# A graph network in one pass over the nodes: tanh rows two steps ahead of their statistics, target rows carried along a chain, and five unused products per step in the first edge pass

## The chip, the cores and the metric

The kernel runs on one core of one Trainium2 chip. The time is that of the device, from the first to the last instruction, in microseconds, as the median of three runs of the same program. TensorE (PE) multiplies and transposes, VectorE (DVE) and ScalarE (ACT) work on rows, GpSimd (POOL) issues indirect transfers, SyncE (SP) issues plain ones. Each engine runs its own list of instructions in order, and semaphores join them.

## The reference

```python
def _layer(h, src, dst, norm, n_nodes, W, b, g, be):        # first network, twice
    h = h @ W
    msg = h[src] * norm[:, None]
    h = segment_sum(msg, dst) + b
    h = tanh(h)
    return layernorm(h) * g + be

def _L1_gnn_ref(h, edge_index, edge_attr, W_e, b_e, W_n, b_n):   # second network
    concat = [h[src], h[dst], edge_attr]
    gated = sigmoid(concat @ W_e + b_e) * softplus(concat @ W_n + b_n)
    return h + segment_sum(gated, dst) / clip(edge_count, 1)

h = relu(layernorm(x));  x = x + _L0_gnn_ref(h, ...)
h = relu(layernorm(x));  x = x + _L1_gnn_ref(h, ...)
```

x has 100,000 rows of 96 float32 numbers; there are 25,000 edges, sorted by target, and the first network adds a loop edge to each node. So only a node that is some edge's target needs anything but its own row. Layer norm takes the mean and the deviation over the 96 columns.

## The kernel before

Rows go through in units of 512: 128 partitions by G = 4 rows. The nodes are NU = 196 units, the edges EU = 49 units, each with its source rows and its target rows. One loop of steps (`run_steps`, partly unrolled, partly loops of four steps) carries all of it: step s works on node unit s, from step S1 = 28 on also on edge unit s - 28 (the first layer for edges), from S2 = 84 on also on edge unit s - 84 (the second layer for edges), and from S3 = 140 on it copies rows of the results for edges back into order (`gather3`, `load_overlay`, `store_overlay`). The steps before 28 also contain a search for the source rows (`fetch`, `find`, `count_even`, `count_odd`). After the steps there is a last pass over the edges for the second network (`step3`).

A node unit takes several steps, a little in each. In step t ACT computes `node_u`, the relu of the centred row (L878), as soon as DVE has written the variances `var_all` (L1419). DVE computes the reciprocal deviations of all rows of a step in one series (`rstds`, L1428 to L1441) and writes one more column into `node_u` (`deviation`, L1462). PE transposes `node_u` (`turn`, L1001), ACT copies the result from PSUM (`copy_ut`, L855), PE multiplies with the first weights (`product`, L1006, a matrix product of float32 as two instructions), and ACT takes the tanh `a1` (L860). In step t + 2 `a1` goes the same way through the second weights and becomes the tanh `a2`. DVE takes statistics (L1410) of all that is new at the head of a step, in `chain_stats`:

```python
u = t - 4 - c.late      # x1, the row with its residual
u = t - 3 - c.late      # a2, the second tanh
if (t - 2).within(n):   # a1, the first tanh; and ad, the tanh of targets
```

`late` is 0 for nodes and 1 for edges. So the second tanh of node unit t - 2, which ACT writes at the end of step t, is read by DVE at the head of step t + 1. After the series DVE writes `node_z` (`scaled`, L1487), `node_x` (`apply_x1`, L1498), ACT writes `node_h` (`relu_x1`, L867), DVE adds both into `node_o` (`add_out`, L1508), and SP stores it.

In the first edge pass each step also has a source row chain like that of the nodes (`edge_u`, `edge_a`, `edge_h`) and a target chain: ACT writes `ud` (L884), DVE forms the messages `msg` (L1616), their running sums along equal targets, `sums` (`sum_link`, L1519), and with them `bd` (`target_sum`, L1580), PE transposes and multiplies `bd`, and ACT takes its tanh `ad`. All of this is in one step: ACT's `edge_u`, DVE's `msg` and `bd`, PE's product of `bd`, ACT's `ad`. The order of ACT's list within a step is: relus of the node rows, the edge rows and the target rows, the search, the node copies, `node_h`, the node tanhs, the edge copies, the edge tanhs, `ad`, `edge_h`.

In the steps from S3 on POOL gathers, for each edge unit, four times 128 target rows and four times 128 source rows out of `h_dst` (`gather3`, L654). SP loads `hs` ahead of it and stores both back.

SP's list in a step is: load of the next node unit, store of node unit s - 6 (waits for `s_o`), the stores of the edge passes, the loads of the second edge pass, the copies from S3 on.

Of the kernel before, what the change touches and what calls it, by code (L numbers as in the profile page):

```python
# [37 lines left out]
P = 128  # L38
N, D = 100000, 96
E, DE = 25000, 64  # L40
G = 4
# [24 lines left out]
STATS = NU + 4  # L66
# [106 lines left out]
def build(nc, x, src, dst, edge_attr, W0, b0, g0, be0, W1, b1, g1, be1, W_e, b_e, W_n, b_n, out):  # L173
    with ExitStack() as ctx:
# [61 lines left out]
        part_i = sb("part_i", [P, P], I32)  # L236
        part = sb("part", [P, P])
        cols = sb("cols", [P, 16])
        first_row = sb("first_row", [P, P])
# [6 lines left out]
        diff = sb("diff", [P, P])  # L246
# [3 lines left out]
        fac = sb("fac", [P, T, 5])  # L250
        fac_fix = sb("fac_fix", [P, 5])
# [19 lines left out]
        class Chain:  # L271


            def __init__(self, name, step0, columns, sets):
# [4 lines left out]
                self.a2 = ring(name + "_a2", D, 2 if name == "node" else R) if name != "e2" else edge.a1[:, :, :, 0:D]  # L279
                self.late = 1 if name == "edge" else 0  # L280
                self.x1 = ring(name + "_x1") if name != "e2" else edge.x1
                self.h = ring(name + "_h", D, 4)
                self.o = ring(name + "_o") if name != "edge" else None
# [36 lines left out]
        ud = sb("ud", [P, G, D])  # L320
# [5 lines left out]
        fct = sb("fct", [P, 2, G, 5])  # L326
# [9 lines left out]
        fct2 = sb("fct2", [P, 2, G, 5])  # L336
# [3 lines left out]
        fct3 = sb("fct3", [P, 2, G, 5])  # L340
# [23 lines left out]
        ut = sb("ut", [P, 4, P * G])  # L364
        TPS = [ctx.enter_context(nc.psum_tensor(f"tp{k}", [P, P * G], F32)) for k in range(4)]
# [51 lines left out]
        hd3_got = ring_sems("hd3_got")  # L417
# [9 lines left out]
        s_sum3, s_fct3, s_res3 = s_sum.again(G * EU), s_fct.again(EU + 1), s_bd.again(EU + 1)  # L427
        s_outfix = s_ends.again(48)
# [19 lines left out]
        def _(sp):  # L448
# [69 lines left out]
            def store_node(u):  # L518
                if u.within(NU):
# [4 lines left out]
                    sp.dma_start(node_rows(out, u), node.o[:, u.slot]).then_inc(node.o_stored[u.slot], 16)  # L524
# [41 lines left out]

            def store_overlay(u):
                if u.within(EU):
                    sp.wait_ge(hd3_got[u.slot], hd3_got.upto(u, 16 * G))
                    sp.dma_start(edge_rows(hd_tab, u), hd3[:, u.slot]).then_inc(back[u.slot], 16)  # L570
                    sp.wait_ge(hs3_laid[u.slot], hs3_laid.upto(u, 16 * G))
                    sp.dma_start(edge_rows(h_src, u), hs3[:, u.slot, :, 0:D]).then_inc(back[u.slot], 16)
# [16 lines left out]
            def step(s):  # L589
# [4 lines left out]
                store(sum_tab[0], sums, sum_stored, a, EU, s_sum, G)  # L594
                store(x_dst, xd, xd_stored, a, EU + 1, s_bd)
                store(z_src, edge.a1, zs_stored, a - 2, EU, edge.s_a1_std)
                store(z_dst, ad, zd_stored, a - 2, EU + 1, s_zd)
# [6 lines left out]
                load_overlay(c + 1)  # L604

# [38 lines left out]
        def _(pool):  # L644
# [128 lines left out]
            def step(s):  # L773
# [3 lines left out]
                if a.number == EU:  # L777
# [1066 lines left out]
```

## Time and profile before

| | |
|---|---|
| median of three runs | 3075.44 us (3074.29 to 3075.82) |
| the profiled execution | 3081.34 us, its span 3079.5 us |
| PE busy | 65% of the span, mean granted clock 0.58 |
| DVE busy | 77% |
| ACT busy | 64% |
| POOL busy | 45% |
| DMA | 322.7 MB, 105 GB/s on average |

The durations in the profile are of one execution. The granted clock is TensorE's, as a share of 2.4 GHz: 0.5 is 1.2 GHz. Spans overlap within an engine, as one instruction may begin before the last has ended.

### The profile page before, as it was taken

The page shows a single profiled execution, that of the slowest core. Times are in us where ns is not written, and L with a number is a line of the kernel's source. Part 1 is how long each engine was busy: PE and PEld are TensorE (multiplying, and loading weights), DVE is VectorE, ACT ScalarE, POOL GpSimd, SP SyncE. Part 2 cuts the span into 40 slices and gives each one's busy share as a digit, 9 for nine tenths or more (in the row PEclk, how much of TensorE's full clock was granted, in tenths as well). Part 3 has the DMA queues.
Part 4 walks back from the last instruction along what each step waited for, and adds up shares of the span by engine and source line. Part 5 has one row for each costly group of instructions (what it writes and reads, how often), then busy time and mean ns, then how long its engine had stood idle before and what let it go on. Part 6 is the DMA issues. An engine that isn't in the chain of part 4 may idle for free.

```text
span 3079.5 us, 48254 instructions
## 1 busy us (share of the span) xinstructions
PE 1992.1 (65%) x8861; PEld 1788.3 (58%) x8861; DVE 2363.7 (77%) x10550; ACT 1985.2 (64%) x6192; POOL 1393.3 (45%) x1723
## 2 busy tenths in 40 slices
PE   3777477777777777566666666545544455468885
PEld 2666477766767776455555555444444444457674
DVE  6999788888888888689999999855555555556664
ACT  2888477787777777666666666655554555457775
POOL 0000445545544552034334444147777776026665
PEclk9887555555555555555555555555555555578887
DMA  4222233333333332234433443324444443046663
GB/s 155 81 85 70 56 84 101 107 95 110 98 93 93 105 103 85 71 93 128 128 120 115 127 127 115 95 68 112 109 111 105 103 111 98 29 123 167 159 161 98
DMA packets 393454, 322.74 MB, mean 105 GB/s; under 512 B 247698, under 2 KB 377517, under 8 KB 393121
## 3 DMA queue, kind: packets, MB, share of 16 engines
q1 hardware_dynamic: 355477, 278.95, 30.8%
q0 software_dynamic: 37792, 42.06, 6.7%
q14 instruction: 159, 1.30, 0.1%
q8 instruction: 26, 0.43, 0.1%
HBM read 182.09 MB, written 161.61 MB: 112 GB/s over the span
## 4 chain that ended last, share of the span: by engine, by line
PE 37%; DVE 32%; ACT 21%; issue 8%; SPq 0%; DVEq 0%; DMA 0%; POOL 0%; ACTq 0%; POOLq 0%
PE q L1006 24%; PE tp L1001 9%; DVE bn_all L1410 8%; ACT node_a L860 3%; DVE node_z L1487 3%; DVE sums L1519 2%; ACT node_u L878 2%; DVE power L1437 2%; ACT edge_h L867 2%; DVE node_o L1508 2%; ACT edge_u L878 2%; ACT ud L884 2%; PE q L1128 1%; DVE edge_x L1498 1%; DVE e_u L1702 1%
## 5 line engine op out<-in xcount | busy, mean ns | idle before, releaser
L1001 PE MATMUL tp<-ident,node_u 128*97 128x128 f32 x784 | 213.8, 423 | 838.1 <-DVE node_u L1462 543.5
L1001 PEld LDWEIGHTS tp<-ident,node_u 128*97 128x97 f32 x784 | 152.9, 259 | 883.3 <-issue 544.5
L855 ACT COPY ut<-tp 97x512 f32<-97x512 f32 (+1 forms) x590 | 339.8, 592 | 462.7 <-PE tp L1001 453.9
L1006 PE MATMUL q<-w,ut 97*128 97x96 f32 x2354 | 571.4, 421 | 62.5 <-ACT ut L855 53.1
L1006 PEld LDWEIGHTS q<-w,ut 97*128 97x128 f32 x2354 | 503.8, 316 | 130.6 <-ACT ut L855 107.8
L1410 DVE BATCH_NORM_STATS2 bn_all<-node_a 128x6 f32<-128x192 f32 x784 | 223.7, 348 | 357.3 <-ACT node_a L860 357.3
L860 ACT ACTIVATE node_a<-q,rstd_all 128x96 f32<-128x96 f32 x1568 | 400.9, 344 | 138.9 <-PE q L1006 138.7
L1006 PE MATMUL q<-w1n,ut 97*128 97x96 f32 x1960 | 448.0, 407 | 2.6 <-ACT ut L855 2.6
L1006 PEld LDWEIGHTS q<-w1n,ut 97*128 97x128 f32 x1960 | 428.7, 320 | 3.9 <-ACT ut L855 3.9
L878 ACT ACTIVATE node_u<-node_x,nmean_all 128x96 f32<-128x96 f32 x784 | 229.3, 369 | 196.9 <-DVE var_all L1419 196.6
L654 POOL DMA_INDIRECT zs<-z_dst,ixr x196 | 248.1, 1266 | 156.4 <-DMA zs<-z_src 92.1
L867 ACT ACTIVATE node_h<-node_x,node_nb,rstd_all 128x96 f32<-128x96 f32 x784 | 304.0, 470 | 6.2 <-DVE node_nb L1467 6.2
L670 POOL TENSOR_TENSOR idle<-idle 128x1 f32<-128x1 f32 x236 | 49.2, 208 | 534.3 <-DMA zs<-z_src 253.2
L654 POOL DMA_INDIRECT edge_x<-in_x_dram,ixr x196 | 212.2, 1082 | 105.7 <-issue 61.1
L659 POOL DMA_INDIRECT out_dram<-res,ixr x196 | 202.1, 1031 | 106.8 <-issue 65.8
L1410 DVE BATCH_NORM_STATS2 bn_all<-node_x 128x6 f32<-128x192 f32 x784 | 224.5, 347 | 26.9 <-issue 26.7
L1487 DVE SCALAR_TENSOR_TENSOR node_z<-node_a,nmean_all,g1b 128x96 f32<-128x96 f32 x784 | 243.6, 311 | 0.0
L654 POOL DMA_INDIRECT xd<-h_dst,ixr x196 | 201.4, 1028 | 78.7 <-issue 71.5
L654 POOL DMA_INDIRECT hs<-h_dst,ixr x196 | 203.7, 1039 | 64.6 <-issue 51.7
L654 POOL DMA_INDIRECT xd<-in_x_dram,ixr x196 | 200.1, 1021 | 53.6 <-issue 53.6
L1001 PE MATMUL tp<-ident,node_a 128*97 128x128 f32 x784 | 198.1, 404 | 11.2 <-DVE node_a L1570 11.2
L1498 DVE SCALAR_TENSOR_TENSOR node_x<-node_z,rstd_all,node_x 128x96 f32<-128x96 f32 x784 | 196.4, 311 | 0.0
(274 smaller groups left out, 4535.8 us busy)
## 6 DMA issues: line engine op xcount, KB each, us to landing
node_x<-in_x_dram SPq DMA_DIRECT2D x196, 192.0 KB, 2.5
out_dram<-node_o SPq DMA_DIRECT2D x196, 192.0 KB, 2.5
sum_tab<-sums SPq DMA_DIRECT2D x98, 192.0 KB, 1.9
hs<-h_src SPq DMA_DIRECT2D x98, 192.0 KB, 3.6
xd<-src_rows SPq DMA_DIRECT2D x25, 512.0 KB, 3.8
z_src<-edge_a SPq DMA_DIRECT2D x49, 196.0 KB, 2.5
z_dst<-ad SPq DMA_DIRECT2D x49, 196.0 KB, 2.6
zs<-z_src SPq DMA_DIRECT2D x49, 196.0 KB, 3.8
```

The costliest lines, as they stand in the source:

```text
L654: pool.indirect_dma_start(out=to, out_offset=None, in_=table, in_offset=bass.IndirectOffsetOnAxis(ap=index, axis=0), bounds_check=bound, o ...
L659: pool.indirect_dma_start(out=table, out_offset=bass.IndirectOffsetOnAxis(ap=index, axis=0), in_=rows, in_offset=None, bounds_check=bound, ...
L855: nc.scalar.copy(ut[0:n, k, :], TPS[k][0:n, :]).then_inc(ready.sem, 1)
L860: i = nc.scalar.activation(to[:, g, :], qv(k, g), ACT.Tanh, scale=scale[:, g:g + 1])
L867: i = nc.scalar.activation(c.h[:, u.slot, g, :], c.x1[:, u.slot, g, :], ACT.Relu, bias=c.nb[:, t.c % 2, g:g + 1], scale=c.rstd[k][:, t.c % ...
L878: i = nc.scalar.activation(c.u[:, w, g, 0:D], c.x[:, t.slot, g, :], ACT.Relu, bias=c.nmean[0][:, w, g:g + 1])
L884: i = nc.scalar.activation(ud[:, g, :], xd[:, t.slot, g, :], ACT.Relu, bias=c.nmean[0][:, w, 2 * G + g:2 * G + g + 1])
L1001: i = pe.transpose(TPS[k][0:n, g * P:(g + 1) * P], rows[:, g, :], ident[:, :])
L1006: i = pe.matmul(qv(k, g), ut[0:w.shape[0], k, g * P:(g + 1) * P], w[:, :], start=True, stop=True)
L1410: i = dve.bn_stats(bn_all[:, o:o + 2, :].rearrange("p g k -> p (g k)"), tiles[:, g:g + 2, :].rearrange("p g d -> p d g"))
L1487: i = dve.scalar_tensor_tensor(out=c.z[:, g, :], in0=c.a2[:, u.c % c.a2.shape[1], g, :], scalar=c.nmean[b][:, w, o + g:o + g + 1], in1=g1b ...
L1498: i = dve.scalar_tensor_tensor(out=c.x1[:, u.slot, g, :], in0=c.z[:, g, :], scalar=c.rstd[b][:, w, o + g:o + g + 1], in1=c.x1[:, u.slot, g ...
```

## The change

1. Lags. The statistics of the node's `a2` are taken at t - 4 and of `x1` at t - 5 (before t - 3 and t - 4), the later parts of a node unit move back by a step with it, and `node_o` is added and stored at s - 6. In the first edge pass `msg`, `sums`, `bd` and `ad` of edge unit t are worked on a step later, in step t + 1, and the statistics of `ad` at t - 3. STATS grows by one step. `node_h` and `node_o` have two slots in place of four, the tanh `a2` four in place of two.
2. Order in `rstds`: `add_out` comes first, `add_be1` for unit s - 2 last; the copy `x1` may be overwritten only when `add_out` has read it.
3. Carried target rows. In the second edge pass two factors make the row `e_h` zero for an edge that isn't the last of its target (`hide_mean`, `hide_rows` in place of `neg_mean`). From S3 on SP loads the rows of `h_dst` plainly, from the last unit to the first (`load_rows`), and DVE carries each target's row backward over its edges (`hold_link`), one link after each of the four rows of `node_x` (`node_rows_and_hold`). The four gathers of target rows a step in `gather3` are gone. One gather and one scatter of 128 rows are added once.
4. In steps 28 to 76 PE begins each step with five products of 97x128x512 whose result nothing reads (`busy`).
5. The set-up computes two more factors and shares buffers.

```diff
@@ chain_stats
-                u = t - 4 - c.late
+                u = t - 5
                 if u.within(n):
                     dve.wait_ge(c.s_x1.sem, c.s_x1.upto(u))
                     i = tile_stats(a + G, c.x1[:, u.slot], G)
-                u = t - 3 - c.late
+                u = t - 4
                 if u.within(n):
                     dve.wait_ge(c.s_a2.sem, c.s_a2.upto(u))
...
-                if e1 and (t - 2).within(n + 1):
+                if e1 and (t - 3).within(n + 1):
@@ rstds
-                w, u = s.c % 2, s - 3
+                w, u = s.c % 2, s - 4
                 series(s, 0)
+                if (s - S2 - 3).within(EU + 1):
+                    hide_mean(s - S2 - 3, w)
+                if (s - 6).within(NU):
+                    add_out(node, s - 6)
                 for g in range(G):
+                    series(s, 1 + g)
                     if beside:
                         scaled(node, u, 1, G, w, g)
-                    series(s, 1 + g)
-                if (u + 1).within(NU):
-                    add_be1(node, u + 1)
                 series(s, 5)
-                if (u - 2).within(NU):
-                    add_out(node, u - 2)
+                if (s - 2).within(NU):
+                    add_be1(node, s - 2)
                 series(s, 6)
@@ edge_apply, k = t - 1
+                if k.within(n):
+                    dve.wait_ge(s_coef.sem, s_coef.upto(k))
+                    dve.wait_ge(c.s_relu.sem, c.s_relu.upto(k))
+                    dve.tensor_tensor(msg[:], c.u[:, k.c % 2, :, 0:D], ...
...
                     for g in range(G):
-                        sum_link(sums, fct, msg, t, g, s_sum)
+                        sum_link(sums, fct, msg, k, g, s_sum)
@@ new on DVE
+            def hold_link(u, g):
+                if u.number == 0 and g == G - 1:
+                    return
+                if u.number != 0 or g != G - 2:
+                    dve.wait_ge(s_hold.sem, s_hold.at(u.times(G, G - 2 - g)))
+                after = hd3[:, u.slot, g + 1, :] if g < G - 1 else hd3[:, (u - 1).slot, 0, :]
+                dve.scalar_tensor_tensor(out=hd3[:, u.slot, g, :], in0=after, scalar=fct3[:, u.c % 2, g, 6:7],
+                                         in1=hd3[:, u.slot, g, :], op0=ALU.mult, op1=ALU.add
+                                         ).then_inc(s_hold.sem, 1)
@@ new on SP
+            def load_rows(u):
...
+                    sp.dma_start(hd3[:, u.slot, 0:n, :], h_dst[0:ES, :].rearrange("(p t) d -> p t d", p=P)
+                                 [:, bass.ds(u.times(-G, T - G), n), :]).then_inc(rows_in[u.slot], 16)
@@ gather3 on POOL
-                before_dmas(6, u)
-                for g in range(G):
-                    gather(hd3[:, u.slot, g, :], h_dst, ixr[:, u.slot, g, 3:4], ROWS - 1, hd3_got[u.slot])
@@ chain on ACT and PE
-                if c is edge and t.within(n + 1):
-                    copy_ut(k, DA, s_udt, s_utd, t)
-                if c is node and (t - 4).within(n):
+                if c is edge and (t - 1).within(n + 1):
+                    copy_ut(k, DA, s_udt, s_utd, t - 1)
+                if c is node and (t - 5).within(n):
...
+                d = t - 1
+                if c is edge and d.within(n + 1):
+                    m = 1 if d.number == n else G
+                    pe.wait_ge(s_bd.sem, s_bd.upto(d))
+                    turn(bd[:, d.c % 2], k, DA, s_udt, m)
@@ new on PE
+            def busy(s):
+                if (s - 1).exists:
+                    pe.wait_ge(node.s_ut1.sem, node.s_ut1.upto(s - 1))
+                for _ in range(5):
+                    pe.matmul(TPS[0][:, :], ident[0:DA, :], ut[0:DA, 0, :], start=True, stop=True)
+
             def step(s):
+                if (s - S1).within(EU):
+                    busy(s)
                 chain(node, 0, s, NU)
```

## Rows read from the trace of the kernel before

**Rows 1.** Busy time by stretch; after POOL the clock, the DMA share and GB/s:

```profile
64.00:253.00 189.00, 135.90 (x704) 126.00 (x705) 171.63 (x848) 152.71 (x623) 12.41 (x72) 0.82 0.27 84
562.90:1240.10 677.20, 511.83 (x2257) 471.35 (x2257) 568.81 (x2622) 515.46 (x1695) 319.39 (x388) 0.52 0.34 97
1390.80:1928.10 537.30, 345.61 (x1440) 303.13 (x1440) 520.26 (x2322) 345.36 (x1082) 229.82 (x238) 0.50 0.40 122
2052.70:2618.50 565.80, 277.31 (x1200) 258.42 (x1200) 324.61 (x1502) 286.12 (x900) 418.20 (x505) 0.50 0.42 105
```

**Rows 2.** The instruction that occurs once a step, in two stretches:

```profile
L1419 DVE TENSOR_SCALAR var_all<-bn_all x49: 177/314/414, 384.3 to 1245.7; 128x40 f32<-128x40 f32 x49
...
L1419 DVE TENSOR_SCALAR var_all<-bn_all x59: 173/180/408, 2030.2 to 2685.9; 128x40 f32<-128x40 f32 x59
```

**Rows 3.** DVE's wait in the last node stretch, 2052.7 to 2618.5 us:

```profile
DVE bn_all L1410 <- ACT node_a L860: 236.0, 50, 4.7
```

**Rows 4.** Timeline of one step of the last node stretch:

```profile
2404.44 0.25 POOL L806 COPY ixr<-idx 128x20 int32 x1
...
2406.64 1.14 PE L1001 MATMUL tp<-ident,node_u 128*97 128x128 f32 x4 [5.75 <-DVE node_u L1462]
...
2412.28 1.03 ACT L860 ACTIVATE node_a<-q,rstd_all 128x96 f32<-128x96 f32 x4 [0.68 <-PE q L1006]
2413.35 1.15 DVE L1410 BATCH_NORM_STATS2 bn_all<-node_a 128x6 f32<-128x192 f32 x4 [4.73 <-ACT node_a L860]
...
2414.85 1.17 ACT L878 ACTIVATE node_u<-node_x,nmean_all 128x96 f32<-128x96 f32 x4 [1.53 <-DVE var_all L1419]
...
2415.87 0.21 POOL L806 COPY ixr<-idx 128x20 int32 x1
```

**Rows 5.** Waits of the first edge pass, 562 to 1240 us:

```profile
DVE msg L1616 <- ACT edge_u L878: 71.1, 35, 2.6
```

**Rows 6.** One step of the first edge pass: ACT, then PE, then DVE:

```profile
1016.85 1.06 ACT L855 COPY ut<-tp 97x512 f32<-97x512 f32 x2
...
1021.31 1.03 ACT L860 ACTIVATE node_a<-q,rstd_all 128x96 f32<-128x96 f32 x4 [0.73 <-PE q L1006]
1022.22 1.33 ACT L855 COPY ut<-tp 97x512 f32<-97x512 f32 x2
...
1029.55 1.03 ACT L860 ACTIVATE ad<-q,fct 128x96 f32<-128x96 f32 x4 [1.01 <-PE q L1006]
...
1017.48 2.02 PE L1006 MATMUL q<-w,ut 97*128 97x96 f32 x8 [0.57 <-ACT ut L855]
...
1033.11 1.17 PE L1001 MATMUL tp<-ident,node_u 128*97 128x128 f32 x4 [3.66 <-ACT node_u L878]
...
1017.09 0.32 DVE L1519 SCALAR_TENSOR_TENSOR sums<-sums,fct,msg 128x96 f32<-128x96 f32 x1
1017.33 0.31 DVE L1487 SCALAR_TENSOR_TENSOR edge_z<-edge_a,nmean_all,g1b 128x96 f32<-128x96 f32 x1
...
1031.50 0.15 DVE L1467 TENSOR_TENSOR edge_nb<-nmean_all,rstd_all 128x4 f32<-128x4 f32 x1
```

**Rows 7.** Timeline of PE in the last pass over the edges:

```profile
2811.34 0.49 PE L1128 MATMUL q<-wa,ut 128*128 128x192 f32 x2
...
2812.09 0.85 PE L1128 MATMUL q<-wa,ut 128*128 128x192 f32 x2
2812.73 0.85 PE L1129 MATMUL q<-wb,ut 128*128 128x192 f32 x2
```

**Rows 8.** Two stretches of the search, columns as in rows 1:

```profile
197.30:200.70 3.40, 3.40 (x12) 3.40 (x12) 1.95 (x10) 1.41 (x6) 0.00 (x0) 0.50 0.03 9
200.70:207.50 6.80, 4.35 (x32) 3.69 (x30) 6.77 (x35) 6.80 (x29) 0.20 (x1) 1.00 0.30 73
```

**Rows 9.** Waits of the search, 64 to 253 us:

```profile
DVE bn_all L1410 <- ACT node_a L860: 15.6, 18, 2.2
```

**Rows 10.** Waits of the second edge pass, 1390.8 to 1928.1 us:

```profile
DVE bn_all L1410 <- issue: 11.3, 9, 1.3
```

More of the change, by code:

```diff
@@ L364, in build @@
         ut = sb("ut", [P, 4, P * G])
+        part, first_row, diff = (ut[:, 1, k * P:(k + 1) * P] for k in range(3))
+        part_i = ut[:, 1, 3 * P:4 * P].bitcast(I32)
         TPS = [ctx.enter_context(nc.psum_tensor(f"tp{k}", [P, P * G], F32)) for k in range(4)]
@@ L565, in load_overlay @@
                     sp.dma_start(hs3[:, u.slot, :, 0:D], edge_rows(h_src, u)).then_inc(hs3_loaded[u.slot], 16)
+            def load_rows(u):
+                if u.number == -1:
+                    for slot in range(R):
+                        sp.wait_ge(hd_stored[slot], hd_stored.all(slot, EU + 1))
+                    sp.dma_start(ends[:, 0, 0:D], h_dst[FIX:FIX + P, :]).then_inc(s_rows_out.sem, 16)
+                if u.within(EU):
+                    if u.number == 0:
+                        sp.wait_ge(s_ends.sem, 64)
+                    if (u - R).exists:
+                        sp.wait_ge(back[(u - R).slot], back.upto(u - R, 32))
+                    n = G - 1 if u.number == 0 else G
+                    sp.dma_start(hd3[:, u.slot, 0:n, :], h_dst[0:ES, :].rearrange("(p t) d -> p t d", p=P)
+                                 [:, bass.ds(u.times(-G, T - G), n), :]).then_inc(rows_in[u.slot], 16)
             def store_overlay(u):
                 if u.within(EU):
-                    sp.wait_ge(hd3_got[u.slot], hd3_got.upto(u, 16 * G))
-                    sp.dma_start(edge_rows(hd_tab, u), hd3[:, u.slot]).then_inc(back[u.slot], 16)
+                    sp.wait_ge(s_hold.sem, s_hold.at(u.times(G, G - 1)))
+                    sp.dma_start(hd_tab[0:ES, :].rearrange("(p t) d -> p t d", p=P)[:, bass.ds(u.times(-G, T - G), G), :],
+                                 hd3[:, u.slot]).then_inc(back[u.slot], 16)
                     sp.wait_ge(hs3_laid[u.slot], hs3_laid.upto(u, 16 * G))
@@ L876, in relu_x @@
                     act.wait_ge(s_var.sem, s_var.upto(t + c.step0))
+                    if c is edge and (t - 2).exists:
+                        act.wait_ge(s_msg.sem, s_msg.upto(t - 2))
                     for g in range(G):
@@ L1056, in chain @@
                     product(k, w0, c.s_q1)
-                if c is edge and t.within(n + 1):
-                    m = 1 if t.number == n else G
-                    pe.wait_ge(s_bd.sem, s_bd.upto(t))
-                    turn(bd[:, w], k, DA, s_udt, m)
+                d = t - 1
+                if c is edge and d.within(n + 1):
+                    m = 1 if d.number == n else G
+                    pe.wait_ge(s_bd.sem, s_bd.upto(d))
+                    turn(bd[:, d.c % 2], k, DA, s_udt, m)
                 if (t - 2).within(n):
@@ new lines, in hold_factors, with node_rows_and_hold @@
+            def hold_factors(u):
+                if u.within(EU):
+                    dve.tensor_copy(fct3[:, u.c % 2], fac[:, bass.ds(u.times(-G, T - G), G), :]).then_inc(s_cont.sem, 1)
+            def node_rows_and_hold(t, u, w):
+                c, v = node, t - 4
+                dve.wait_ge(c.s_z.sem, c.s_z.upto(v))
+                dve.wait_ge(c.s_xb.sem, c.s_xb.upto(v))
+                dve.wait_ge(s_cont.sem, s_cont.upto(u))
+                dve.wait_ge(rows_in[u.slot], rows_in.upto(u))
+                for g in range(G):
+                    i = residual_row(c, v, 1, G, w, g)
+                    if g == G - 1:
+                        i.then_inc(c.s_x1.sem, 1)
+                    hold_link(u, G - 1 - g)
```

238 lines of the change are left out of this document (131 added, 107 removed).

## The prediction

> **What bounds the kernel now.** I read the page first, then busy time and clock by stretch [rows 1] and the pace of the steps from the one instruction that occurs once in each, `var_all` [rows 2], then in each stretch the waits, and at last one step of the timeline. The reader should see four different limits.
>
> - Last node stretch (steps 134 to 195): 58 gaps between 2030.2 and 2685.9 us give 11.30 us a step [rows 2], yet no engine but POOL is busy over 60% [rows 1]. DVE waits 236 us in 50 steps for `node_a` from ACT [rows 3]. It is a ring: DVE gives `node_u`, PE turns and multiplies, ACT writes the second tanh, and DVE takes its statistics of that tanh at the head of the very next step.
> - First edge pass (steps 28 to 76): 48 gaps give 17.95 us [rows 2], at a granted clock of 0.52 [rows 1], nearly all the time the lower level, 1.2 GHz. DVE waits 71.1 us in 35 steps for `edge_u` [rows 5]. The ring is PE, ACT, PE: the `ad` product, its tanh, `edge_h`, the `node_u` of the next step [rows 6].
> - Second edge pass (84 to 133): DVE is busy 97% [rows 1] and its one listed wait is "issue", 11.3 us in 9 times [rows 10]: the jump of its loop, 1.26 us once in four steps. DVE is the limit.
> - Search (0 to 27): DVE is busy 91% [rows 1] and waits 15.6 us in 18 steps for `node_a` [rows 9].
>
> **Last node stretch, worked out.** The new order takes statistics of the second tanh two steps later, so the wait is gone, and three candidates are next.
> DVE: of the 11.30 us 4.73 are the wait [rows 2, 4]; 6.57 is work. Added: four links of the carried target rows, woven among the four `node_x` rows. No such row exists; the nearest is the chain of `sums` woven with `edge_z`, an instruction every 0.24 us though each lasts 0.31 [rows 6], so 0.95, and one copy of factors, 0.1. That makes 7.6, plus the jump, 1.26/4 = 0.3 [rows 10]: 7.9 us.
> PE and ACT: the turn of `node_u` starts at 2406.64, the second tanh ends at 2412.28 + 1.03 = 2413.31, after it ACT needs its 1.17 us of `node_u` for the next step, whose turn waits for it [rows 4]: 6.67 + 1.17 = 7.84, with two semaphores 7.95.
> POOL: eight gathers and two small copies fill 2404.44 to 2415.87, 11.4 us [rows 4], so POOL would be the limit if it kept them. Four go (with the idle instruction ahead of them nearly half, 5.4), 6.0 stay. In their place SP issues one plain load a step; SP then has six transfers a step at some 0.6 us, 3.6 us, and waits only for semaphores given a step earlier or early in this step. The new load is issued some 7 us before DVE wants it plus what is left of a step, so I cost it at nothing; if that cover fails, DVE stands in front of the links with all of the next statistics behind it.
> Two rings of 7.9 and 7.95 jostle; I take 8.1. Ends: 7.7 (jump hidden, semaphores free) and 8.8 (0.7 of late rows). 61 steps x (11.3 - 8.1) = **-195 us** (-220 to -153).
>
> **First edge pass, worked out.** Lagging the message, `bd` and `ad` by a step takes DVE's wait away. Its own work is 568.8/677.2 of a step, 15.1, with the jump 15.5 us [rows 1, 10]. But the PE and ACT ring does not contain DVE's wait and stays: `ad` tanh at 1029.55, `node_u` turn at 1033.11, 3.6 us later; copies, `node_h`, two tanhs until the copy of the edge turn at 1022.22, 5.4 us after the first at 1016.85; from the end of that copy, 1022.8, 6.7 us of three products and a turn until the `ad` tanh [rows 6]. So the lag alone gives nothing here while the clock is at 1.2 GHz. What changes the ring are the five products.
> Their price: no row has 512 columns. Products of 192 columns come as pairs of instructions: from 2812.09 to the next pair at 2812.73 is 0.64 us, so 1.67 ns a column and instruction; that is at 1.2 GHz, as the pair itself takes 0.85 there and 0.49 a moment before, at 2.4 [rows 7]. I take half, 0.83 ns, for the upper level. Five products are ten instructions of 512 columns, 4.3 us at 2.4 GHz and 8.5 us at 1.2. The upper bound adds the fixed part that short products show, (2.02/8 - 96 x 1.67 ns) = 0.09 each [rows 6]: 9.4.
> They stand in the 3.6 us in which PE idles, and ACT isn't ready to copy until 5.6 us after the last product, because its edge relus stand ahead of the copy. So a burst of 4.3 is hidden, with the turn behind it; one of 8.5 is not.
> The clock: in the search, 3.4 us of PE without a gap at 0.50 were followed by 6.8 us at 1.00 in which PE was busy 4.35 [rows 8], and the mean over such steps is 0.82 [rows 1]. So I expect a burst that begins at 1.2 GHz to end at 2.4, a little under the middle of its two prices, 6.0 us, with the node turns and products behind it at 2.4. Then PE has only the edge turns to do while ACT runs `node_h` and two tanhs, 3.5 us, so the clock may fall again in there. Ring: burst 6.0, first turn 0.65 (somewhat over half of the 1.17 at 1.2 GHz [rows 6]), ACT from the first copy to the edge copy 5.0 (5.9 now, from 1016.85 to 1022.8, less the 0.7 and 0.2 that it waits for products at 1.2 [rows 6]), edge products 6.7 at 1.2 GHz or half of it, 3.3, at 2.4; with a third to a half of that gain 5.0 to 5.6. The sum is 16.7 to 17.3; I take 17.2. 49 x (17.95 - 17.2) = **-37 us**. Ends: all at 2.4 GHz, the ring is 4.3 + 0.65 + 5.0 + 3.3 = 13.3 and DVE's 15.5 binds: -120. Edge products wholly at 1.2: 18.3: +17.
>
> **The rest.** Search: 15.6/18 = 0.87 us a step is the most to win; the search's own products, copies and counts are close behind (DVE is at 91%), so 0.55 x 25 = **-14** (-22 to 0). Tail of the edge chain, steps 77 to 84, node steps with a dwindling edge part, where I give the change 1.9 of the 3.2 us that it saves in the last stretch, in 7 steps: **-13**. Second edge pass: two more small operations a step on the engine that binds, each like `edge_nb`, 0.15 us long, of which 0.07 overlaps, as in the woven links [rows 6]: 49 x 0.16 = **+8** (0 to +15, without the overlap). Six more set-up operations on DVE ahead of the edge pass, +1; one more step of draining the pipeline, +5, and half of it may hide behind the stores. Last pass over the edges (2709 us on): untouched.
> Sum: -195 - 37 - 14 - 13 + 8 + 1 + 5 = -245. The profiled execution took 3081.3 us (span 3079.5, 1.9 around it), the median of the runs is 3075.4; the sum is 8% of either, so I subtract it from the median: **2831 us** (2836 for the profile).
>
> **Rivals.**
> 1. The clock is back at 1.2 GHz before the edge products in each step. For: PE idles some 3 us there, and the whole pass as it is, PE busy 76% in gaps and pieces, has 0.52 [rows 1]. Against: the 6.8 us at 1.00 with a third idle [rows 8]. Then the edge pass is at 18.3: 2831 + 54 = 2885 us. The Trainium skill, TensorE: Matmul & The Clock Gate, "Loop structure matters more than you think", states that products which stand in a loop with a wait before each are left at the low clock. By that rule this would be the outcome; the trace's search steps agree only in part, as their clock goes up and down within a step.
> 2. The burst is caught by a clock that is still up, and DVE's 15.5 us binds: 2831 - 83 = 2748 us. For: in the search the clock is up 0.82 of the time [rows 1]; against: its bursts come every 10 to 11 us, here they would be 16 apart.
> 3. The last node stretch finds another limit near 10 us: plain row loads late (SP's queue holds them behind the waits for `s_o`, `s_hold`, `back`), or DMA, whose share goes from 0.42 at 11.3 us towards 0.55 [rows 1]. 61 x 1.9 more: 2947 us.
> 4. The lag doesn't free the last stretch at all (a further ring of 11.3 us, such as through the reused `node_h` or `node_o` slots, now two instead of four): 2831 + 195 = 3026 us.
> 5. Slower than before: the burst never lifts the clock. Then it is 8.5 to 9.4 us in front of the node turn, ACT starts to copy at 9.7 to 10.6 after the last product instead of 5.6, and the step is 22.0 to 23.0. It decides from 17.95 + 208/49 = 22.2 us on; at 23.0 it is +247 - 208: 3115 us. Against it: the stretch without a gap in [rows 8] was followed by the upper level.
>
> **Numbers.** Forecast 0.40 (own range 2795 to 2870), rival 1 0.20, rival 2 0.14, rival 3 0.14, rival 4 0.05, rival 5 0.04, others (both 1 and 3, small ones) 0.03. The range for 8 in 10 reaches rivals 1 and 2 and nearly 3: 2745 to 2935. Faster by over 0.2% (which is about what a measurement of this kernel can tell) 0.94, within it 0.01, slower 0.05.
>
> **What the new profile would show.** In the last node stretch: `var_all` 8.1 us apart, no wait of DVE for `node_a`, PE's turn waiting for ACT's `node_u`, POOL idle in a quarter of the time. In the edge pass: steps of 17.2, the clock near 0.75, burst instructions that begin near 0.85 us and end at 0.43, DVE waiting no more for `edge_u`. In the second edge pass 0.16 us more a step. I would be wrong first of all if the clock in the edge pass stayed under 0.6 or over 0.9, and next if the last stretch had DVE waiting for loads.

## The result and the profile after

The changed kernel takes 2697.65 us (median of 4 runs, 2693.63 to 2703.09), the kernel before 3075.26 beside it: a ratio of 0.8774, 95% interval 0.8756 to 0.8791. That is 133 us below the forecast of 2831, and 47 us below the range given for 8 in 10 (2745 to 2935). The profiled execution took 2700.2 us (span 2698.4), 381 us less than the profiled one of before.

The difference by stretch, read from the starts of `var_all`, which occurs once in each step:

| stretch (steps) | before, us | after, us | difference | predicted |
|---|---|---|---|---|
| first `var_all` to step 30 | 339.4 | 314.4 | -25.0 | -14 |
| first edge pass (30 to 77) | 842.1 | 714.9 | **-127.2** | **-37** |
| tail of the edge chain (77 to 85) | 100.6 | 86.5 | -14.1 | -13 |
| second edge pass (85 to 133) | 640.8 | 644.2 | +3.4 | +8 |
| last node stretch with its entry (133 to 196) | 718.2 | 502.5 | -215.7 | -195 |
| set-up, drain, last pass | | | -2.4 | +6 |

Three terms are more than 10 us off, all on the same side; the first edge pass is two thirds of the error, the last node stretch and the search are the rest of it. Busy time by stretch, of the kernel after; after POOL the granted clock, the DMA share and GB/s (search, first edge pass, second, last node stretch, as in [rows 1]):

```profile
67.00:296.00 229.00, 175.88 (x929) 163.34 (x928) 223.17 (x1111) 202.76 (x824) 15.34 (x88) 0.82 0.25 83
374.00:1064.00 690.00, 552.75 (x3194) 408.47 (x3193) 671.72 (x3164) 600.83 (x2040) 450.80 (x481) 0.96 0.39 115
...
1160.00:1803.00 643.00, 415.23 (x1737) 365.48 (x1736) 624.13 (x2858) 411.80 (x1289) 265.99 (x277) 0.50 0.38 120
1890.00:2260.00 370.00, 263.39 (x1138) 244.16 (x1139) 359.56 (x1662) 265.75 (x854) 213.37 (x269) 0.50 0.57 157
```

Against [rows 1] the clock of the first edge pass went from 0.52 to 0.96, not to the 0.75 that was forecast (over 0.9 was the prediction's own first sign of being wrong); in the last stretch DVE went from 57% to 97% busy with the clock still at 0.50. The pace, the rows that answer to [rows 2]: 47 gaps of the first edge pass (15.2 us) and 49 of the last node stretch (7.81 us):

```profile
L1459 DVE TENSOR_SCALAR var_all<-bn_all x48: 177/181/192, 358.5 to 1073.4; 128x40 f32<-128x40 f32 x48
...
L1459 DVE TENSOR_SCALAR var_all<-bn_all x50: 173/181/412, 1878.5 to 2261.4; 128x40 f32<-128x40 f32 x50
```

The first edge pass on PE, the answer to [rows 6], one step from burst to burst:

```profile
803.74 1.10 PE L1028 MATMUL q<-w,ut 97*128 97x96 f32 x8 [0.84 <-ACT edge_a L877]
...
804.68 4.48 PE L1115 MATMUL tp<-ut,ident 97*128 97x512 f32 x10
...
809.00 0.60 PE L1023 MATMUL tp<-ident,node_u 128*97 128x128 f32 x4
...
809.43 0.60 PE L1023 MATMUL tp<-ident,node_a 128*97 128x128 f32 x4
...
811.09 1.13 PE L1028 MATMUL q<-w,ut 97*128 97x96 f32 x8 [1.05 <-ACT ut L872]
...
815.30 1.13 PE L1028 MATMUL q<-w,ut 97*128 97x96 f32 x8 [1.31 <-ACT ut L872]
...
818.58 1.10 PE L1028 MATMUL q<-w,ut 97*128 97x96 f32 x8 [0.84 <-ACT edge_a L877]
...
819.52 2.77 PE L1115 MATMUL tp<-ut,ident 97*128 97x512 f32 x6
```

Every duration is the one at 2.4 GHz: four turns in 0.60 where [rows 6] have 1.17, eight products in 1.1 where they have 2.02. Ten burst instructions take 4.32 us (804.68 to 809.00), so 0.43 each. (The last row holds only the first six of its ten; the window ends there.) The 3.66 us of idle time ahead of the `node_u` turn [rows 6] are gone: the burst stands in them. What is left of idle time is 1.05, 1.31 and 0.84. Through 804 to 819 DVE has no wait at all, and its period is 14.8 to 14.9; its longest wait in 400 us is this one (us in total, times, longest):

```profile
DVE edge_x L1532 <- ACT edge_h L884: 4.9, 8, 0.9
```

Most gaps between steps are 14.9; now and then there is a pair of about 15.3 and 15.9, because the clock does fall, from 410 us on once in 61 to 106 us, and a burst begins at 1.2 GHz:

```profile
406.19 1.37 PE L1028 MATMUL q<-w1n,ut 97*128 97x96 f32 x8
408.05 1.99 PE L1028 MATMUL q<-w,ut 97*128 97x96 f32 x8 [0.50 <-ACT edge_a L877]
409.84 6.33 PE L1115 MATMUL tp<-ut,ident 97*128 97x512 f32 x10
416.00 0.60 PE L1023 MATMUL tp<-ident,node_u 128*97 128x128 f32 x4
```

This burst is what I had expected of every step: begun at 1.2 GHz, 6.2 us to the next turn (6.0 forecast), 2.4 GHz behind it. Behind the first three steps of the pass it happens in 8 of 46.

The last node stretch, the answer to [rows 4]:

```profile
2000.83 1.17 PE L1023 MATMUL tp<-ident,node_u 128*97 128x128 f32 x4 [2.23 <-ACT node_u L898]
...
2006.50 1.04 ACT L877 ACTIVATE node_a<-q,rstd_all 128x96 f32<-128x96 f32 x4 [0.68 <-PE q L1028]
...
2007.41 1.17 ACT L898 ACTIVATE node_u<-node_x,nmean_all 128x96 f32<-128x96 f32 x4
```

and its waits, 1890 to 2260 us:

```profile
PE tp L1023 <- ACT node_u L898: 107.3, 48, 2.3
...
POOL idle L687 <- DMA hs<-h_src: 66.7, 40, 3.1
...
DVE node_o L1598 <- ACT node_h L884: 2.7, 13, 0.3
```

The turn starts at 2000.83 and again at 2008.63, 7.80 us later: turn, copy, products, second tanh, `node_u`, turn, the ring that was added up to 7.84. The 236 us in which DVE waited for `node_a` [rows 3] are gone, and POOL, with four gathers left, now waits for its input.

### The profile page after: what moved, and what is told of

The parts are those of the page before. It is cut to its first block, busy times and chain, and to the rows that moved or that the text cites. A ratio compares the mean times of both kernels' runs of the same rounds, so it can differ in the third digit from the quotient of the medians.

```text
span 2698.4 us, 49663 instructions
## 1 busy us (share of the span) xinstructions
PE 1927.9 (71%) x9351; PEld 1616.7 (60%) x9351; DVE 2405.2 (89%) x10909; ACT 1960.5 (73%) x6192; POOL 1234.0 (46%) x1489
## 4 chain that ended last, share of the span: by engine, by line
DVE 33%; ACT 28%; PE 27%; issue 9%; DMA 1%; SPq 1%; DVEq 0%; POOL 0%; ACTq 0%; POOLq 0%
PE q L1028 14%; DVE bn_all L1450 7%; PE tp L1023 7%; ACT node_a L877 5%; ACT node_u L898 4%; ACT node_h L884 3%; ACT ut L872 3%; PE tp L1115 3%; DVE sums L1609 3%; DVE node_x L1559 2%; ACT edge_h L884 2%; ACT edge_a L877 2%; DVE edge_x L1559 2%; DVE e_u L1795 2%; PE q L1162 2%
## 5 line engine op out<-in xcount | busy, mean ns | idle before, releaser
L1028 PE MATMUL q<-w,ut 97*128 97x96 f32 x2354 | 457.5, 356 | 169.5 <-ACT ut L872 130.3
L1028 PEld LDWEIGHTS q<-w,ut 97*128 97x128 f32 x2354 | 399.8, 257 | 224.2 <-ACT ut L872 177.9
L1023 PE MATMUL tp<-ident,node_u 128*97 128x128 f32 x784 | 188.8, 383 | 421.9 <-ACT node_u L898 299.2
L1023 PEld LDWEIGHTS tp<-ident,node_u 128*97 128x97 f32 x784 | 140.5, 233 | 480.8 <-ACT node_u L898 341.8
L1028 PE MATMUL q<-w1n,ut 97*128 97x96 f32 x1960 | 373.3, 355 | 1.8 <-ACT ut L872 1.8
L1028 PEld LDWEIGHTS q<-w1n,ut 97*128 97x128 f32 x1960 | 352.4, 269 | 3.1 <-ACT ut L872 3.1
L671 POOL DMA_INDIRECT edge_x<-in_x_dram,ixr x196 | 256.9, 1311 | 89.2 <-issue 68.2
L1115 PE MATMUL tp<-ut,ident 97*128 97x512 f32 x490 | 242.3, 646 | 0.0
L1450 DVE BATCH_NORM_STATS2 bn_all<-node_x 128x6 f32<-128x192 f32 x784 | 225.4, 350 | 11.7 <-issue 11.4
L1559 DVE SCALAR_TENSOR_TENSOR node_x<-node_z,rstd_all,node_x 128x96 f32<-128x96 f32 x784 | 208.7, 313 | 0.3 <-issue 0.2
L1609 DVE SCALAR_TENSOR_TENSOR sums<-sums,fct,msg 128x96 f32<-128x96 f32 (+1 forms) x585 | 184.7, 316 | 9.2
```

Source lines behind the costliest of these rows:

```text
L671: pool.indirect_dma_start(out=to, out_offset=None, in_=table, in_offset=bass.IndirectOffsetOnAxis(ap=index, axis=0), bounds_check=bound, o ...
L1023: i = pe.transpose(TPS[k][0:n, g * P:(g + 1) * P], rows[:, g, :], ident[:, :])
L1028: i = pe.matmul(qv(k, g), ut[0:w.shape[0], k, g * P:(g + 1) * P], w[:, :], start=True, stop=True)
L1115: pe.matmul(TPS[0][:, :], ident[0:DA, :], ut[0:DA, 0, :], start=True, stop=True)
L1450: i = dve.bn_stats(bn_all[:, o:o + 2, :].rearrange("p g k -> p (g k)"), tiles[:, g:g + 2, :].rearrange("p g d -> p d g"))
L1559: return dve.scalar_tensor_tensor(out=c.x1[:, u.slot, g, :], in0=c.z[:, g, :], scalar=c.rstd[b][:, w, o + g:o + g + 1], in1=c.x1[:, u.slot ...
```

## The experiments

The two halves of the change were taken apart first, then the number and the place of the unused products, then the two parts of what frees the last stretch. The step of the first edge pass is given as the mean over steps 30 to 77. The totals are from four sessions, in which the kernel before had medians of 3062.5 to 3076.8 us; small differences between kernels are therefore read from the steps and not from the totals.

**The lag without the products.**

```
 def step(s):
-    if (s - S1).within(EU):
-        busy(s)
     chain(node, 0, s, NU)
```

> The changed kernel without the five unused products; all lags and carried rows stay. Theory of the prediction (the PE and ACT ring holds the edge pass while the clock is low, so the lag alone wins nothing there): edge pass at about 18.0 us a step and granted clock about 0.5, last node stretch unchanged at 7.8; 49 x (18.0 - 14.9) = +150 us on the changed kernel, some 2850 us. Rival (the lag is what shortens the edge pass, and the products are of little account): steps of 15 to 16 us, 2700 to 2750 us.

Measured: 2825.8 us (ratio to before 0.918, 0.915 to 0.921). The pace (47 gaps, 17.8 us) and the busy time with the clock:

```profile
L1457 DVE TENSOR_SCALAR var_all<-bn_all x48: 176/179/225, 356.6 to 1194.8; 128x40 f32<-128x40 f32 x48
```

```profile
450.00:850.00 400.00, 306.62 (x1320) 282.48 (x1320) 328.50 (x1540) 301.09 (x989) 207.94 (x242) 0.50 0.34 98
```

PE, with the old idle time ahead of the turn:

```profile
700.38 1.99 PE L1028 MATMUL q<-w,ut 97*128 97x96 f32 x8
706.04 1.17 PE L1023 MATMUL tp<-ident,node_u 128*97 128x128 f32 x4 [3.66 <-ACT node_u L898]
```

The lag alone gives the first edge pass nothing (17.92 to 17.83): DVE has lost its wait, and the PE and ACT ring, which does not contain it, goes on at 1.2 GHz. That part of the prediction held. The other stretches stay within 3.5 us of the changed kernel's. The total is 24 us under the 2850 expected, because the changed kernel's mean step is 15.2 us and not the 14.9 that was put in.

**The products without the lag**, at the head of steps 28 to 76 of the kernel before.

```
+def busy(s):
+    if (s - 1).exists:
+        pe.wait_ge(node.s_ut1.sem, node.s_ut1.upto(s - 1))
+    for _ in range(5):
+        pe.matmul(TPS[0][:, :], ident[0:DA, :], ut[0:DA, 0, :], start=True, stop=True)
 def step(s):
+    if (s - S1).within(EU):
+        busy(s)
```

> The kernel before with five unused 97x128x512 products at the head of each step of the first edge pass, and nothing else: no lag, no carried rows. If the products alone keep the clock up and the lag is of little account, edge pass at 15 to 15.5 us a step, clock over 0.9, total 3075 - 49 x 2.7 = about 2940 us. If both are needed (the burst covers the low clock, but DVE still waits for edge_u, which comes behind the copies and tanhs of the same step): 16 to 17.5 us a step, 2980 to 3055 us. If the clock falls again without the lag: burst of 8.6 us ahead of the node turn, 20 us or more a step, over 3170 us.

Measured: 2970.2 us (0.965, 0.960 to 0.969), steps of 15.67.

```profile
400.00:1130.00 730.00, 588.96 (x3264) 433.51 (x3264) 692.83 (x3248) 619.32 (x2087) 452.72 (x481) 0.93 0.39 111
```

This lies between the two theories. So of the 2.7 us a step, the products alone give 2.25, the lag 0.09 alone and 0.46 on top of them. Between 450 and 850 us DVE's wait for `edge_u`, 41.4 us in the same window of the kernel before (71 over the longer one of [rows 5]), is down to 3.2 with no lag: it had been a consequence of the low clock. The lag's share comes from steps that no longer slip (single ones of 16.5 to 19 here).

**How many products.** Three kernels with one, two and three, one with six, one with eight; the edit is the number in `range(5)`.

> The changed kernel with one unused product (two instructions of 512 columns, 0.9 us at 2.4 GHz, 1.7 at 1.2) instead of five at the head of an edge step. If PE must run a long unbroken stretch in each step for the clock to stay up: clock 0.5 and 17.8 us a step as with none, 2825 us. If the clock, once up, is held by the step's own work with a little help: 14.9 to 15.2 us, 2700 us.

> The changed kernel with two unused products (1.7 us at 2.4 GHz, 3.4 at 1.2). Long stretch needed: between, 17 to 17.8 us a step and 2800 us. Little help is enough: 14.9 to 15.2 and 2700 us.

> The changed kernel with three unused products (2.6 us at 2.4 GHz, 5.2 at 1.2). If DVE's own work is the limit of the edge step with five products, and three hold the clock too: 14.9 to 15.2 us a step, clock over 0.9, 2698 us within 10. If three don't hold it: 17 us or more, 2790 us or more.

> The changed kernel with eight unused products (6.9 us at 2.4 GHz instead of 4.3). DVE's own work as the limit with a PE and ACT ring of 14.0 us close behind it: the ring grows by 2.6 to 16.6 less what is hidden in the 3.6 us in which PE idles; a burst of 6.9 does not fit, so 15.5 to 16.6 us a step, 2730 to 2780 us. If the ring has more room than I think: 14.9, 2698 us.

> The changed kernel with six unused products instead of five (5.2 us at 2.4 GHz instead of 4.3). The ring of PE and ACT with five is 14.0 and DVE holds 14.9; with six the ring is 14.9. If the falls of the clock with five (granted 0.96) cost what is above 14.9 (15.2 on average) and six end them: 15.0, 2690 us. If DVE's jumps and the ring's 14.9 jostle: 15.4 to 15.6, 2710 to 2720 us.

| products | total, us | us a step | clock, 450 to 850 us | PE busy there | PE idle ahead of the `node_u` turn, us |
|---|---|---|---|---|---|
| 0 | 2825.8 | 17.83 | 0.50 | 77% | 3.66 |
| 1 | 2830.3 | 18.01 | 0.50 | 86% | 1.90 |
| 2 | 2791.8 | 17.11 | 0.61 | 88% | 0.19 at 1.2 GHz, 1.91 at 2.4 |
| 3 | 2743.0 | 16.14 | 0.77 | 83% | 0 at 1.2 GHz, 1.05 at 2.4 |
| 5 | 2697.65 | 15.21 | 0.96 | 80% | 0 |
| 6 | 2715.5 | 15.44 | 0.97 | 85% | 0 |
| 8 | 2793.7 | 17.24 | 0.97 | 86% | 0 |

One and two products came out as the first theory of each had it, three between its two, eight above its range (2730 to 2780), six in the range of its second theory.

(The kernel with six also ran six instead of three rounds of a small iteration on DVE ahead of the pass; the steps 26 to 30 are 5.6 us longer for it, and its step time is not touched.) PE's busy share does not tell the clock: 86% goes with 0.50 and with 0.97. Nor does the length of its work without a gap: with one product PE runs from 705.57 to 719.29 us, 13.7 us, without one and stays at 1.2 GHz. Up to five the clock rises; behind it the burst itself is the price. With eight two steps in three take 16.6 (the others are pairs of 17.5 and 18.4 at a fall of the clock), which is the PE and ACT ring, 14.06 us with five where DVE is ahead (bursts start at 380.88 and 394.94), plus three products of 0.86. With six the ring is 14.9, level with DVE, and each fall of the clock costs a pair of 15.7 and 16.7 instead of 15.3 and 15.9.

With two, steps of 16.0 and 18.2 alternate for the most part. At 1.2 GHz the two products nearly fill the idle time ahead of the turn, and the clock rises behind it; at 2.4 GHz they are over earlier, the idle time is back, and the clock falls:

```profile
701.90 1.17 PE L1023 MATMUL tp<-ident,node_u 128*97 128x128 f32 x4 [0.19 <-ACT node_u L898]
...
717.91 0.68 PE L1023 MATMUL tp<-ident,node_u 128*97 128x128 f32 x4 [1.91 <-ACT node_u L898]
```

With three the clock goes up and down too, and PE's timeline shows where:

```profile
665.25 2.77 PE L1115 MATMUL tp<-ut,ident 97*128 97x512 f32 x6
669.07 0.68 PE L1023 MATMUL tp<-ident,node_u 128*97 128x128 f32 x4 [1.05 <-ACT node_u L898]
669.59 0.60 PE L1023 MATMUL tp<-ident,node_a 128*97 128x128 f32 x4
671.67 1.13 PE L1028 MATMUL q<-w,ut 97*128 97x96 f32 x8 [1.48 <-ACT ut L872]
672.63 1.72 PE L1028 MATMUL q<-w1n,ut 97*128 97x96 f32 x8
674.14 1.06 PE L1023 MATMUL tp<-ident,edge_u 128*97 128x128 f32 x4
```

The burst is over 1.05 us before `node_u` is there, a second gap of 1.48 follows, and the clock falls in the products behind it (0.60 for a turn, then 1.06).

**The same number, spread out.** Three at the head, one ahead of the edge product, one ahead of the target product; and the same with four at the head.

```
     turn(c.a1[:, (t - 2).slot, :, 0:DA], k + 1, DA, c.s_tp2)
+if c is edge and t.within(n):
+    pe.matmul(TPS[0][:, :], ident[0:DA, :], ut[0:DA, 0, :], start=True, stop=True)
 if t.within(n):
     pe.wait_ge(c.s_ut1.sem, c.s_ut1.upto(t))
...
+if c is edge and t.within(n):
+    pe.matmul(TPS[0][:, :], ident[0:DA, :], ut[0:DA, 0, :], start=True, stop=True)
 if c is edge and d.within(n + 1):
     pe.wait_ge(s_utd.sem, s_utd.upto(d))
```

> The changed kernel with the same five unused products a step, but in three places of the edge step: three at the head, one ahead of the edge product, one ahead of the target product, where PE idles 1.3 and 0.8 us. Theory A (what keeps the clock up is how much PE has to do in a step, wherever it stands): clock about 0.96 as with five at the head, steps 14.9 to 15.2, total 2698 us within 8. Theory B (it takes one unbroken stretch; three give 2.6 us only): as with three, clock about 0.77, steps alternate between 14.9 and 17 to 18, 2743 us or more.

> The changed kernel with six unused products a step: four at the head, one ahead of the edge product, one ahead of the target product. Theory A (amount a step): the clock is up at least as much as with five, and the ring of PE and ACT doesn't grow as it did with six at the head (that step went to 15.4 with pairs of 15.7 and 16.7 us): 14.9 to 15.1, 2690 to 2698 us. Theory B (unbroken stretch): the four at the head decide, clock 0.85 to 0.9, steps of 15.5 to 15.8, about 2720 us.

Measured: 2775.5 us for five in three places, 16.8 us a step over the whole pass, from the tenth step on 17.1 each time; 2708.2 us for six, 15.45 a step, clock 0.92. PE with five spread out:

```profile
708.16 2.77 PE L1119 MATMUL tp<-ut,ident 97*128 97x512 f32 x6
711.98 0.68 PE L1023 MATMUL tp<-ident,node_u 128*97 128x128 f32 x4 [1.05 <-ACT node_u L898]
712.49 0.60 PE L1023 MATMUL tp<-ident,node_a 128*97 128x128 f32 x4
714.57 2.02 PE L1028 MATMUL q<-w,ut 97*128 97x96 f32 x8 [1.48 <-ACT ut L872]
716.38 1.91 PE L1028 MATMUL q<-w1n,ut 97*128 97x96 f32 x8
718.09 1.06 PE L1023 MATMUL tp<-ident,edge_u 128*97 128x128 f32 x4
```

Theory A, the amount a step, fell: the same ten instructions give 17.1 instead of 14.9. Theory B has the total ("2743 us or more") and nearly the clock (0.80 measured), but not the steps, which do not alternate. It is worse than three alone (2743), as the product ahead of the edge product begins at 1.2 GHz in each step (719.80, 1.48 us for its two instructions) and lies on the ring. Six spread out came between the two theories. It has four products at the head, and its idle time ahead of the turn is nearly gone:

```profile
718.05 0.68 PE L1023 MATMUL tp<-ident,node_u 128*97 128x128 f32 x4 [0.20 <-ACT node_u L898]
...
720.64 1.13 PE L1028 MATMUL q<-w,ut 97*128 97x96 f32 x8 [1.47 <-ACT ut L872]
```

What three and three-and-two have in common, and five at the head does not, is the pair of gaps, 1.05 and 1.48 us, on the two sides of the node turns. So it is shown that the place counts, and not the number alone. Over all these kernels the clock follows the gap ahead of the `node_u` turn at 2.4 GHz: 1.91 us with 0.61, 1.05 with 0.77 and 0.80, 0.20 with 0.92, none with 0.96 and 0.97. What is not shown is which side of it acts. The length of the burst at the head and the idle time behind it change together in every one of them; a kernel with the gap filled by something else than products, or with the burst and the gap both there, was not run.

**Is DVE the limit now?** One more DVE instruction of 0.55 us a step.

```
 dve.tensor_tensor(msg[:], c.u[:, k.c % 2, :, 0:D],
                   coef[:, k.c % 2, 0, :].unsqueeze(2).broadcast_to([P, G, D]), ALU.mult)
+dve.tensor_tensor(msg2[:, :, 0:D], c.u[:, k.c % 2, :, 0:D],
+                  coef[:, k.c % 2, 0, :].unsqueeze(2).broadcast_to([P, G, D]), ALU.mult
```

> The changed kernel with one more DVE instruction of 0.55 us in each step of the first edge pass: the message product written a second time, into a buffer that nobody reads. If DVE's own work is the limit of the edge step at 14.9: steps grow by 0.55 to 15.45, +27 us, 2725 us; more than that if the longer step lets the clock down. If PE and ACT are the limit: 0 to +5 us, 2700 us.

Measured: 2708.3 us, 15.49 a step. The usual gap went from 14.93 to 15.38, by 0.45 for an instruction of 0.55, so DVE sets it. But the total rose by 11, not by 27. The pass rose by 13: the clock falls as often as before, but the pairs of 15.3 and 15.9 are gone, as the slower DVE covers what a fall costs PE. The tail of the edge chain is 4 us shorter. Both limits lie within 1 us of each other.

**The last node stretch: the rows by loads, but no lag.** The kernel before with one plain load a step in place of the four gathers; edges with the same target do not get that target's row.

```
-for g in range(G):
-    gather(hd3[:, u.slot, g, :], h_dst, ixr[:, u.slot, g, 3:4], ROWS - 1, hd3_got[u.slot])
+sp.dma_start(hd3[:, u.slot], edge_rows(h_dst, u)).then_inc(hd3_got[u.slot], 16)
```

> The kernel before, in which the four gathers of target rows in each step of the last node stretch are replaced by one plain load of G rows a partition; it leaves out that edges with the same target get that target's row. No statistics are moved. Theory of the prediction: the ring through DVE's statistics of the second tanh holds 11.3 us, POOL falls to half busy and nothing is won: 3075 us within 10, step 11.2 to 11.3. Rival: POOL's gathers were the limit (POOL was the only engine near 100%): step near 8 to 9, about 2900 us.

Measured: 3080.7 us (1.0006, 0.999 to 1.002), the stretch at 11.35 a step. The busy time from 2052 to 2618 us and DVE's wait:

```profile
2052.00:2618.00 566.00, 275.92 (x1196) 257.19 (x1195) 328.42 (x1500) 285.30 (x897) 241.88 (x279) 0.50 0.42 106
```

```profile
DVE bn_all L1417 <- ACT node_a L867: 233.8, 50, 4.7
```

POOL fell from 418 us [rows 1] to 242 and nothing moved; DVE waits as before [rows 3].

**The lag, but POOL's gathers kept.** The changed kernel with four gathers a step into a free buffer, which nobody reads.

```
 pool.wait_ge(hs3_loaded[u.slot], hs3_loaded.upto(u))
+before_dmas(6, u)
+for g in range(G):
+    gather(zd2[:, u.slot, g, 0:D], h_dst, ixr[:, u.slot, g, 3:4], ROWS - 1, again[u.slot])
 before_dmas(5, u)
```

> The changed kernel with four gathers a step added on POOL in the last node stretch, into a buffer that is free there; what they fetch is not used. It gives POOL back the load of the kernel before (eight gathers a step, 11.4 us) and keeps the lag. Theory of the prediction (POOL would be the limit if it kept its gathers, so moving them to SP is half of what freed this stretch): steps 140 to 188 at 11.3 to 11.6 us, about 2870 us. Rival (only the lag mattered, POOL's gathers overlap with the rest): 7.8 to 8.5 us a step, under 2735 us.

Measured: 2881.3 us, 11.39 a step, in the forecast interval. POOL's round from copy to copy is 11.5 to 11.9 us around here:

```profile
2095.71 0.37 POOL L828 COPY ixr<-idx 128x20 int32 x1
...
2107.21 0.21 POOL L828 COPY ixr<-idx 128x20 int32 x1
...
2119.14 0.21 POOL L828 COPY ixr<-idx 128x20 int32 x1
```

```profile
DVE node_x L1566 <- DMA xd<-h_dst: 144.4, 34, 6.3
```

DVE waits for the plain row loads (2000 to 2400 us), though they are not POOL's. In SP's list they stand behind the store of `hs3`, and that store waits for POOL's gathers, 178.3 us in 22 steps between 2000 and 2260 us:

```profile
SPq L589 <- DMA hs<-h_dst,ixr: 178.3, 22, 9.5
```

So each half of the change to this stretch is worth nothing alone (11.35 and 11.39), and both together 3.5 us a step: two limits at 11.3 and 11.4 lay side by side.

**Products in the last stretch too**, three at the head of steps 140 to 188.

> The changed kernel with three unused 97x128x512 products also at the head of each step of the last node stretch (steps 140 to 188). Theory A (PE and ACT ring at 7.8 us, of which PE's turns and products at 1.2 GHz are about 2.5 us): with the clock up the ring falls under DVE's own 7.5 to 7.6 us, DVE binds: step 7.55, total 2698 - 49 x 0.25 = about 2685 us. Theory B (three products do not lift the clock): they take 5.1 us ahead of the turn, step 9 us or more, 2755 us or more. Theory C (clock up, but DVE at 96% was the limit already): 7.8 unchanged, 2698 us.

Measured: 2691.0 us (0.874, 0.871 to 0.877), the stretch at 7.69. The clock there is 0.89 (0.50 after), DVE 98% busy:

```profile
1900.00:2240.00 340.00, 287.17 (x1330) 188.91 (x1330) 332.86 (x1556) 239.69 (x794) 208.84 (x262) 0.89 0.59 161
```

Theory A holds with half its gain: doubling the clock there buys 0.12 us a step (49 steps in 377.0 us against 382.0 to 383.3 in the kernels without these products), and DVE, 98% busy, is the likely limit behind it. In the totals the gain does not show clear of noise: the interval of the ratio overlaps with that of the changed kernel (0.8756 to 0.8791).

**The version that beats both**: five products up to step 83, three in steps 134 to 194.

```
-if (s - S1).within(EU):
+if (s - S1).within(EU + 7):
     busy(s)
+if (s - S3 + 6).within(EU + 12):
+    busy(s, 3)
```

> The changed kernel with the five products in seven more steps behind the first edge pass (77 to 83) and three in steps 134 to 195, which is the last node stretch and the drain of the second edge pass. Of the last stretch the run with three products there showed -6 us. If the low clock (0.50 to 0.55) is also what holds the tail steps, another 0.5 to 1 us in each of 13: 2680 to 2686 us. If DVE and ACT hold those: 2691 us or a little more.

Measured: 2681.4 us, median of 4 runs (2671.2 to 2688.1), ratio to before 0.8726, 0.8711 to 0.8742; that of the changed kernel is 0.8774, 0.8756 to 0.8791. The intervals do not meet, and the total is in the range of the first theory. In the profiled execution, which is the fastest of the four at 2671.2, the steps 133 to 141 take 69.9 us instead of 74.4, 141 to 190 372.5 instead of 383.0, and 190 to 196 39.1 instead of 45.1. Steps 141 to 190 have the same three products as in the run above, where they took 377.0, so single profiled executions of this kernel tell such a stretch to some 5 us.

## Why the prediction was wrong

**The term that failed: the clock in the first edge pass** (-37 forecast, -127 measured over steps 30 to 77, 90 of the 136 us between the forecast sum of -245 and the -381 of the profiled executions). The text had the burst begin at 1.2 GHz in every step, 6.0 us, and the clock fall once more before the edge products, because PE "has only the edge turns to do while ACT runs `node_h` and two tanhs, 3.5 us". Measured, 38 of the 46 bursts behind the first three steps begin at 2.4 GHz and take 4.3 us, and the edge products run at 2.4 GHz. The 3.5 us were right as ACT's time and wrong as PE's idle time:

```profile
811.40 1.56 ACT L884 ACTIVATE node_h<-node_x,node_nb,rstd_all 128x96 f32<-128x96 f32 x4
812.06 1.06 PE L1028 MATMUL q<-w1n,ut 97*128 97x96 f32 x8
812.85 1.93 ACT L877 ACTIVATE node_a<-q,rstd_all 128x96 f32<-128x96 f32 x8
813.39 0.60 PE L1023 MATMUL tp<-ident,edge_a 128*97 128x128 f32 x4
```

ACT takes from 811.40 to 814.78, 3.4 us, but PE's own node products lie within that until 813.12 and the edge turns until 813.99; PE then idles for 1.31. In the kernel before, at 1.2 GHz, there was no idle time at that place at all (turns from 1021.01 to 1022.93, edge product from 1022.87): PE's work halves with the clock and ACT's does not, so a higher clock opens gaps, and they have to be worked out at that clock. The large idle stretch of the kernel before was the other one, 3.66 us ahead of the `node_u` turn. I used it only as room in which the burst hides, and did not ask what filling it does to the clock. The kernels with fewer products and with five spread out show that this place decides, though not whether the shorter gap or the longer burst does it.

**Rival 2 is what happened**, for the edge pass: DVE binds. It had a chance of 0.14 and the figure of 2748. Its condition, a burst caught by a clock that is still up, is what the trace shows. It came out lower still, because DVE's step is 14.9 and not 15.5 (29 us over the pass), and the last stretch and the search gave 32 us more than their terms. Of the 0.6 us, 0.4 had been put in for the jump of DVE's loop, which shows as no wait of DVE between 450 and 850 us; the rest is open. With all of them 2831 - 83 - 29 - 32 comes to 2687. The mean step is 15.21 instead of 14.9, 15 us in 47 steps: 5 of them in steps 30 to 34, where the pass begins, 10 behind, most of them the pairs at a fall of the clock. That makes 2702, and the smaller terms make up the rest. The ring of PE and ACT with all at 2.4 GHz was put at 13.3 and measured at 14.06; the sum left out the 0.84 us in which PE waits for `edge_a`.

**Rival 1 and the rule behind it.** Edge products back at 1.2 GHz in each step, 18.3 us: with five products at the head they ran at 2.4 GHz and the step took 14.9. The Trainium skill, TensorE: Matmul & The Clock Gate, "Loop structure matters more than you think", has matmuls with a long wait for a DMA ahead of each go cold; the prediction told it without the word long, and the waits here are short ones for ACT. The runs agree as far as the length goes: with a wait of 3.66 us a step, and with one of 1.90, the clock stayed at 0.50; with 1.05 and 1.48 close together it fell; and with waits of 1.05, 1.31 and 0.84 spread over 14.9 us it stayed at 0.96.

**What held.** The lag alone does nothing for the first edge pass (17.83 against 17.92). A burst costs 0.43 us an instruction of 512 columns at 2.4 GHz, as worked out from the 192-column pairs. A longer burst goes onto the ring (eight: 16.6). In the last stretch the PE and ACT ring of 7.84 was measured at 7.80, DVE at 7.6 to 7.7 where the clock was up (sum 7.9), POOL gives no limit once four gathers are gone, and would give one of 11.4 with them. The plain loads are hidden, so rival 3 did not come; rival 4 and rival 5 did not either. The tail is right to 1 us, the second edge pass is +3.4 in place of +8.

**What was mis-sized.** Last stretch: 8.1 a step with 0.15 to 0.2 for two rings that jostle; measured 7.81, no jostling, -216 instead of -195. POOL idles there in 42% of the time, not in a quarter. Search: 0.55 us a step forecast, 0.75 measured (10.72 to 9.96 over steps 3 to 26), with another 8 us in the steps on both sides.

## What to carry to other kernels

Where TensorE sits at its lower clock although it is busy 70 to 85% of the time, look for the longest idle stretch in its period, not at the share: in this kernel work put into just that stretch was free and sped up all the rest, and the same work elsewhere cost. Work out the period anew with PE's durations at the upper clock and the other engines' as they are, before asking whether the clock will fall: PE's idle gaps grow, and the filling has to be long enough for them. And where two limits lie within 1%, expect each half of a change to measure as nothing, and try them together before dropping one.

## What the runs showed of the hardware that was not expected

- A single product a step, 86% PE busy and 13.7 us of each step without a gap, left the clock at 0.50 and won nothing (18.01 us a step against 17.83); five lifted it to 0.96 at 80% busy.
- With two products the idle time ahead of the turn was 0.19 us at 1.2 GHz and 1.91 at 2.4: the clock rose, which opened the gap, and fell again in the next step.
- Five products spread over a step settle into a fixed pattern (17.1 us in every step from the tenth on), in which the clock falls and rises at the same two places each time; with three at the head the pattern is irregular, 14.9 to 18.2.
- DVE's wait for `edge_u` fell from 41.4 us to 3.2 (450 to 850 us) when the unused products had raised TensorE's clock, without a change to DVE's order: a wait can be a consequence of another engine's clock.
